# Gated cross-attention with routed experts: maxima by four heads up to batch 3, and the first batches' fronts regrouped

## What was changed

- The number of batches whose maxima go by quarters rises from 2 to 4. Their transposes get a wait for the routing that shares the bank `y_ps`, and the routing waits for them.
- For the later batches the first half is transposed between the two units of a slot, ScalarE copies the maxima between the slot's two exponentials, and each load has its own semaphore: four heads of scores wait for one load.
- Transposes and projections of batches 1 and 2 move ahead of the first slot, with their copies on ScalarE; the loop starts at slot -9, not -12.
- The Q stores of batch 0, half of its Q loads and its quarters are issued by ScalarE instead of SyncE.

```diff
-BY_QUARTER = 2
+BY_QUARTER = 4
-FIRST_SLOT = -12
+FIRST_SLOT = -9
...
-PLACED = {("store0", 1): -9, ("store1", 1): -8, ("store2", 1): -7, ("load_stack", 1): -6,
-          ("turn_xn", 2): -7, ("xnT", 2): -7, ("project_qk", 2): -6, ("qk", 2): -6,
-          ("part0", 2): -5, ("rest", 2): -4, ("part1", 2): -3, ("part2", 2): -2,
+PLACED = {("part2", 1): -8, ("store0", 1): -9, ("store1", 1): -8, ("store2", 1): -7, ("load_stack", 1): -6,
+          ("part0", 2): -6, ("rest", 2): -5, ("part1", 2): -4, ("part2", 2): -3,
...
# SyncE
-                                 mT[half][2 * HALF * r:2 * HALF * (r + 1), :]).then_inc(max_in[half], DMA)
+                                 mT[half][2 * HALF * r:2 * HALF * (r + 1), :]).then_inc(max_in[half][r], DMA)
...
-                    if b is not None and b < BY_QUARTER:
+                    if b is not None and 0 < b < BY_QUARTER:
                         load_quarter(b, q)
...
# ScalarE
             first_q()
+            for part in range(3):
+                store_first_q(part)
+            copy_xn(1)
+            act.wait_ge(parts_out[0], 3 * DMA)
+            act.wait_ge(stack_ones, 1)
+            for half in range(2):
+                load_first_q(half)
+            copy_qk(1)
             place_v(0)
+            copy_xn(2)
+            copy_qk(2)
...
                     exponentials(b, 2 * pair)
+                for half in range(2):
+                    m = due(slot, f"max{half}")
+                    if m is not None and m >= BY_QUARTER:
+                        copy_max(m, half)
+                if b is not None:
                     exponentials(b, 2 * pair + 1)
...
                         copy_quarter(b, q)
+                        if b == 0:
+                            load_quarter(q)
...
# TensorE
-                        if score_batch >= BY_QUARTER and s % 8 == 0:
-                            wait(pe, max_in[s // 8], score_batch - BY_QUARTER, 2, 2, DMA)
+                        if score_batch >= BY_QUARTER and s % 4 == 0:
+                            wait(pe, max_in[s // 8][s // 4 % 2], score_batch - BY_QUARTER, 1, 1, DMA)
...
+                    if i == 0 and max_batch is not None:
+                        turn_max(max_batch, 0)
...
                 wait(pe, quarter_ready, batch, q, 4)
+                wait(pe, kept_ready, batch - 3 if q < 3 else batch - 2)
...
                 else:
-                    pe.wait_ge(quarter_ready, 4 * BY_QUARTER)
+                    pe.wait_ge(bias_ready, 1)
+                if batch + 2 < BY_QUARTER:
+                    wait(pe, quarter_ready, batch + 2, 3, 4)
...
+                wait(pe, qk_ready, min(batch + 5, NB - 1))
+                wait(pe, v_ready, min(batch + 2, NB - 1))
...
                 if batch == 0 and k == 0:
+                    wait(pe, quarter_ready, BY_QUARTER - 1, 4, 4)
...
-            wait(pe, part0_ready, 0)
-            keep_busy(3)
+            for batch in (1, 2):
+                turn_xn(batch)
+                project_qk(batch)
+            keep_busy(4)
```

More of the change, by code:

```diff
@@ L206, in build @@
         stack_in = [[sem(f"stack_in{i}_{half}") for half in range(2)] for i in range(STACKS)]
-        max_in = [sem("max_in0"), sem("max_in1")]
+        max_in = [[sem(f"max_in{half}_{r}") for r in range(2)] for half in range(2)]
         quarter_in = [sem(f"quarter_in{q}") for q in range(4)]
@@ L283, in store_part, with store_first_k, load_first @@
                     sp.dma_start(dst, src).then_inc(parts_out[batch % 2], DMA)
[L285 to L303, removed]
+            def store_first_k(part):
+                slots = (slice(1, 6, 2), slice(2, 5, 2), slice(0, 1))[part]
+                dst = qk_scr[0][1, slots].rearrange("s d r p q -> (d r p) s q")
+                src = parts[0][:, part, 1, :].unsqueeze(1).broadcast_to(list(dst.shape))
+                sp.wait_ge(k0_split, (1, 3, 4)[part])
+                sp.dma_start(dst, src).then_inc(k0_out, DMA)
+            def load_first(t, half, r):
+                pairs = slice(half * HALF, (half + 1) * HALF)
+                src = qk_scr[0][t, :, :, r, pairs].rearrange("s d p q -> (s d) (p q)")
+                dst = stack[0][r * GROUP:r * GROUP + HROWS, t, pairs].rearrange("z p q -> z (p q)")
+                sp.dma_start(dst, src).then_inc(stack_in[0][half], DMA)
             def load_stack(batch):
@@ L349, in _ @@
             for part in range(3):
[L350 to L354, removed]
+                store_first_k(part)
+            sp.wait_ge(k0_out, 3 * DMA)
+            sp.wait_ge(stack_ones, 1)
+            for half in range(2):
+                for r in range(2):
+                    load_first(1, half, r)
+            sp.wait_ge(parts_out[0], 3 * DMA)
+            for half in range(2):
+                load_first(0, half, 0)
             for slot in range(FIRST_SLOT, LAST_SLOT):
@@ L549, in _ @@
             draw_rest()
+            fill_ones(1)
+            fill_ones(2)
             roots(1)
@@ L553, in _ @@
             norm1(2)
-            fill_ones(1)
+            fill_ones(3)
             for slot in range(FIRST_SLOT, LAST_SLOT):
@@ L566, in _ @@
                         split_max(b, half)
-                if slot in (-6, -4):
-                    fill_ones(2 if slot == -6 else 3)
                 b = due(slot, "part0")
@@ L682, in copy_max @@
                 wait(act, mT_mm, batch - BY_QUARTER, half + 1, 2)
-                wait(act, max_in[half], batch - BY_QUARTER - 1, 2, 2, DMA)
+                for r in range(2):
+                    wait(act, max_in[half][r], batch - BY_QUARTER - 1, 1, 1, DMA)
                 nc.scalar.copy(mT[half][:], front_b[0:4 * HALF, 0:SEQ]).then_inc(mT_ready, 1)
@@ L714, in copy_kept, with store_first_q, load_first_q, load_quarter @@
                 nc.scalar.copy(keptT[batch % 2 if batch < 7 else 2][:], front_b[0:BIAS_ROWS, 0:SEQ]).then_inc(keptT_ready, 1)
+            def store_first_q(part):
+                ready, slots = ((part0_ready, slice(0, 3)), (part1_ready, slice(3, 5)), (part2_ready, slice(5, 6)))[part]
+                dst = qk_scr[0][0, slots].rearrange("s d r p q -> (d r p) s q")
+                src = parts[0][:, part, 0, :].unsqueeze(1).broadcast_to(list(dst.shape))
+                act.wait_ge(ready, 1)
+                act.dma_start(dst, src).then_inc(parts_out[0], DMA)
+            def load_first_q(half):
+                pairs = slice(half * HALF, (half + 1) * HALF)
+                src = qk_scr[0][0, :, :, 1, pairs].rearrange("s d p q -> (s d) (p q)")
+                act.dma_start(stack[0][GROUP:GROUP + HROWS, 0, pairs].rearrange("z p q -> z (p q)"),
+                              src).then_inc(stack_in[0][half], DMA)
+            def load_quarter(q):
+                half, r = q // 2, q % 2
+                wait(act, quarter_ready, 0, q + 1, 4)
+                act.dma_start(stack[0][r * GROUP + HROWS:r * GROUP + SROWS, 0, half * HALF:(half + 1) * HALF, :],
+                              quarterT[q][:]).then_inc(quarter_in[q], DMA)
             first_k()
@@ L731, in _ @@
                         copy_quarter(b, q)
[L732 to L735, removed]
+                        if b == 0:
+                            load_quarter(q)
                 b = due(slot, "xnT")
-                if b is not None and b > 0:
+                if b is not None and b > 2:
                     copy_xn(b)
                 b = due(slot, "qk")
-                if b is not None and b > 0:
+                if b is not None and b > 2:
                     copy_qk(b)
@@ L1134, in project_v, with units @@
                 last.then_inc(v_mm, 1)
-            def units(peak_batch, peak_pair, score_batch, score_pair):
+            def units(peak_batch, peak_pair, score_batch, score_pair, max_batch):
                 for i in range(2):
@@ L1317, in _ @@
                 score_batch, score_pair = pair_of(slot, "scores")
-                units(peak_batch, peak_pair, score_batch, score_pair)
+                b = due(slot, "turn_max0")
+                units(peak_batch, peak_pair, score_batch, score_pair, b if b is not None and b >= BY_QUARTER else None)
                 b = due(slot, "turn_o")
@@ L1330, in _ @@
                     project_v(b)
[L1331 to L1334, removed]
+                b = due(slot, "turn_max1")
+                if b is not None and b >= BY_QUARTER:
+                    turn_max(b, 1)
                 b = due(slot, "locate")
```

## The computation

```python
x = x + tanh(g_xattn) * attention(layernorm(x), ctx, ctx)   # 8 batches x 256 tokens x 128, 16 heads of 8
#   scores = Q K^T / sqrt(8); attn = softmax(scores); out = attn V, projected by Wo
x = x + tanh(g_ffn) * experts(layernorm(x))
#   logits = xt @ wg; idx = argmax; 8 experts, capacity 256 tokens each, in order of the tokens
#   y = gate * (W[idx] xt + b[idx]) for the tokens kept
```

## Where the time went without the edit

| | |
|---|---|
| time, median of two runs | 198.6 us |
| profiled execution: time, span | 192.5 us, 190.8 us |
| mean granted TensorE clock | 0.973 of full speed |
| TensorE matmul busy | 160.7 us (84%) |
| VectorE busy | 136.3 us (71%) |
| GpSimd busy | 111.4 us (58%) |
| ScalarE busy | 101.6 us (53%) |
| 115.8 to 132.9 us (one batch): TensorE, VectorE, ScalarE busy | 16.14, 13.69, 10.88 of 17.10 us |
| 60.87 to 80.0 us: TensorE busy, granted clock | 16.39 of 19.13 us, 0.85 |

### Profiler output for the unedited kernel

One profiled execution on the slowest core, in us unless ns is written; L12 is line 12 of the kernel. 1 busy time (PEld: TensorE's weight loads), 2 busy tenths in 40 slices (PEclk: granted clock), 3 DMA queues, 4 the chain that ended last, 5 costly groups with the idle time before them and its releaser, 6 DMA issues.

```text
span 190.8 us, 4715 instructions
## 1 busy us (share of the span) xinstructions
PE 160.7 (84%) x1588; PEld 96.3 (51%) x1589; DVE 136.3 (71%) x344; ACT 101.6 (53%) x240; POOL 111.4 (58%) x232
## 2 busy tenths in 40 slices
PE   7867968777992998699979997997999799976864
PEld 2432324434551554366657675665666467742533
DVE  2788775683975479779858885986898562059895
ACT  2312354684953567686557575665765567521150
POOL 3585684194745474759686882457346453919800
PEclk9999996999997599999999999999999999999999
DMA  5465294734197607744561546203003001300002
GB/s 178 153 189 174 85 233 125 172 84 121 42 207 224 166 6 218 229 109 118 183 165 45 168 141 137 37 26 112 3 31 116 2 1 33 110 27 0 3 9 74
DMA packets 22294, 20.30 MB, mean 106 GB/s; under 512 B 2032, under 2 KB 17920, under 8 KB 22272
## 3 DMA queue, kind: packets, MB, share of 16 engines
q1 hardware_dynamic: 21408, 19.22, 36.7%
q10 hardware_dynamic: 864, 0.79, 1.3%
HBM read 12.51 MB, written 7.36 MB: 104 GB/s over the span
## 4 chain that ended last, share of the span: by engine, by line
PE 47%; DVE 14%; issue 7%; SPq 4%; DMA 2%; POOL 1%; ACT 1%; DVEq 0%; ACTq 0%; POOLq 0%
PE o_ps L1211 12%; PE peak_ps L1161 10%; PE y_ps L1295 8%; DVE negmax L856 6%; DMA stack<-mT 2%; PE st_ps L1171 2%; PE post_ps L1250 2%; PE post_ps L1224 2%; PE post_ps L1237 2%; PE front_ps L1122 2%; SPq L283 2%; PE post_ps L1244 1%; PE front_ps L1132 1%; PE post_ps L1231 1%; DVE sum L1035 1%
## 5 line engine op out<-in xcount | busy, mean ns | idle before, releaser
L856 DVE TENSOR_REDUCE negmax<-peak_ps 128x2 f32<-128x512 f32 x128 | 81.5, 684 | 26.5 <-PE peak_ps L1161 26.1
L689 ACT ACTIVATE probs<-st_ps 128x512 f32<-128x512 f32 x128 | 69.8, 596 | 45.0 <-PE st_ps L1171 44.8
L1161 PE MATMUL peak_ps<-stack 48*128 48x256 bf16 x256 | 41.8, 278 | 15.5 <-DVE negmax L856 6.3
L1171 PE MATMUL st_ps<-stack 50*128 50x256 bf16 x256 | 41.6, 279 | 0.0
L1161 PEld LDWEIGHTS peak_ps<-stack 48*128 48x128 bf16 x256 | 18.8, 95 | 38.4 <-DVE negmax L856 21.5
L1211 PE MATMUL o_ps<-probs,vaug 128*32 128x256 f32 x512 | 36.3, 400 | 0.0
L541 POOL TENSOR_TENSOR masked<-x2T,mask 128x512 f32<-128x512 f32 x24 | 27.7, 1157 | 2.3 <-DMA mask<-mask_scr 2.3
L1295 PE MATMUL y_ps<-weT,masked 128*128 128x128 f32 x192 | 26.3, 281 | 1.6 <-DVE res L930 1.6
L1295 PEld LDWEIGHTS y_ps<-weT,masked 128*128 128x128 f32 x192 | 23.2, 192 | 3.0 <-issue 2.8
L1171 PEld LDWEIGHTS st_ps<-stack 50*128 50x128 bf16 x256 | 18.8, 96 | 1.9 <-issue 1.0
L1211 PEld LDWEIGHTS o_ps<-probs,vaug 128*32 128x32 f32 x512 | 14.8, 112 | 9.2 <-issue 2.7
(11 more groups left out here) (161 smaller groups left out, 249.8 us busy)
## 6 DMA issues: line engine op xcount, KB each, us to landing
stack<-qk_scr SPq DMA_DIRECT2D x28, 192.0 KB, 4.1
qk_scr<-parts SPq DMA_DIRECT2D x16, 192.0 KB, 2.6
mask<-mask_scr SPq DMA_DIRECT2D x6, 512.0 KB, 3.8
qk_scr<-parts SPq DMA_DIRECT2D x16, 128.0 KB, 2.3
qk_scr<-parts SPq DMA_DIRECT2D x16, 64.0 KB, 1.9
x_sb<-in_x SPq DMA_DIRECT2D x6, 128.0 KB, 2.5
stack<-qk_scr SPq DMA_DIRECT2D x8, 96.0 KB, 2.4
out<-res SPq DMA_DIRECT2D x6, 128.0 KB, 2.0
```

The costliest lines, as they stand in the source:

```text
L689: nc.scalar.activation(probs[:, s], st_ps[s % 2][:], ACT.Exp, scale=SCALE).then_inc(exp_ready, 1)
L856: nc.vector.tensor_reduce(negmax[:, half, :, r, p], peak_ps[s % 2][:].rearrange("z (t k) -> z t k", t=TILES), axis=AX.X, op=ALU.max, negat ...
L1161: made = nc.tensor.matmul(peak_ps[s % 2][:, t * SEQ:(t + 1) * SEQ], stack[batch % STACKS][rows, 0, pair, t * P:(t + 1) * P], stack[batch % ...
L1171: made = nc.tensor.matmul(st_ps[s % 2][:, t * SEQ:(t + 1) * SEQ], stack[batch % STACKS][rows, 1, pair, t * P:(t + 1) * P], stack[batch % S ...
```

## Timing with the edit

Slower: a run takes 4.0% more time than it did.

The changed kernel took 200.17 us (median of 11 runs, 197.19 to 202.58). The kernel before, run beside it, took 195.74 us (median of 10, 190.08 to 203.24), not the 198.6 us of its two first runs. The ratio is 1.0405, 95% interval 1.0264 to 1.0547: slower. (It leaves out disturbed executions of both kernels, the profiled one of the changed kernel among them, so it isn't the quotient of the two medians, 1.023.) The forecast was 193.0 us, and faster.

A forecast was written before the change was run, and what follows sets the result against it. From 97 us on TensorE was taken to set the pace, busy 16.1 of 17.1 us per batch. Gains of 3.3 + 2.5 + 1 less 1 us made 5.8 us, giving 193.0 us, range 188.5 to 197.0.

The forecast's parts named there:

- The fronts push the first peaks by about 1 us, which the shorter slots return: Start: projections of batches 1 and 2, now ahead, delay first peaks about 1 us; shorter slots behind return it.
- 2.5 us from batches 2 and 3: First scores of batches 2 and 3: maxima by quarters remove both load waits, some 5 us, counted as 2.5.
- the late input of batch 5: Slot 14: batch 5's transposes need its late x and context, so TensorE would meet that wait 2 us later.
- about 1 us against it: Batches 2 and 3: eight quarter transposes instead of four halves, plus waits on the shared bank, cost about 1 us.
- About 3.3 us from batches 4 to 7: First scores of batches 4 to 7: earlier maxima and waiting for one load cover each batch's wait, about 3.3 us.
- 1 us from batch 0's quarters leaving SyncE: TensorE's 2.0 us wait for a quarter's load shrinks as batch 0's quarters leave SyncE: 1 us gained.
- The slower case that was named: Batch 2's fronts delay first peaks 3 us, shared bank stalls each quarter of batches 2 and 3: 201 us; slower 0.08.

The follow-up runs named there:

- both parts of the start put back: Changed kernel with GpSimd's memsets and the fronts of batches 1 and 2 as before, its slots and ScalarE's batch 0 loads kept: 197.67 us, ratio 1.0115.

## Afterwards

### Why the prediction was wrong

**The main cause lies in the start: two GpSimd memsets were moved beside VectorE's first work.** In the profiled execution the first scores came 6.4 us later (31.9 against 25.5 us), while the whole kernel lost 4% (ratio 1.0405); with the start as before and the rest of the change in place, the ratio was 0.9995. The memsets fill stacks 1 and 2 with ones, and a hunk that the list of changes and the excerpt of the diff leave out moved them ahead of the roots of batch 1. The kernel before with only those memsets moved took 198.24 us against 193.57, ratio 1.0306 (1.0232 to 1.038). VectorE's normalisation of batch 0 took 2.75 us there and in the changed kernel, 0.98 in the kernel before and in the changed kernel with the memsets put back; its cast took 1.95 to 2.28 us instead of 0.36. Both end within 0.3 us of the end of the memsets. TensorE, idle for 1.8 us meanwhile, then ran at 1.2 GHz: its granted clock from 9 to 23 us was 0.51 in the changed kernel and 1.00 before. The memsets alone account only for the beginning of that stretch: with nothing but them moved TensorE idled 2.2 us, and its clock from 9 to 23 us was 0.90; with them put back in the changed kernel it was 0.76. The long stretch at 1.2 GHz is seen only with both edits of the start. The prediction priced the listed parts of the change and passed over the memsets; no term of its sum holds them.

The Trainium skill, page "SBUF — State Buffer", section "Who interferes with whom", says that VectorE shares a port pair with GpSimd, that copies, casts and tensor_scalar can enter two-port modes, and that in such a mode whichever of the two engines issues first holds the pair for its whole instruction while the other blocks. The trace agrees that the blocking is whole (1.84 us of memsets; the normalisation took 1.8 us longer and the cast 1.6). It doesn't show which issued first: the held operation's record begins at 5.65 us, ahead of the memsets of the stacks at 6.13, and it didn't get in between them either. The page also says that a tensor_reduce doesn't contend. With the memsets put back in the changed kernel the trace agrees: a row maximum from 27.68 to 28.37 us, wholly beside a GpSimd memset, took 0.69 us, as its neighbours did (0.68).

**"The fronts push the first peaks by about 1 us, which the shorter slots return": wrong in size, and little of it came back.** With the memsets back, the changed kernel still took 197.32 us against 193.57 (ratio 1.0233), and its first peak stood at 19.86 us, 4.3 late. The fronts of batches 1 and 2 come ahead of the first peaks and bring their waits along: TensorE idled 2.38 us for GpSimd's normalisation of batch 1, where the kernel before ran seven fillers (matmuls whose results nobody reads), and 1.87 us for a ScalarE copy of batch 2 that is queued behind ScalarE's wait for the Q stores, and fell to 1.2 GHz. With filler matmuls in those gaps the clock stayed full and the first peak came at 17.87 us: 2.0 us of the 4.3 went with the clock, 2.3 are left for the order. Six more fillers, which the changed kernel has just ahead of the first peak, are part of that order: with the memsets back they ran from 17.64 to 19.93 us, while the loads that the peak needs had landed by about 17.0. No run took them out, so what that would give isn't shown. The shorter slots returned part of the delay at most: from batch 0's first scores to batch 1's it fell from 6.4 to 4.9 us in the changed kernel, and with the memsets back it rose from 3.4 to 4.0.

The costs of the memsets and of the fronts overlap, since both leave TensorE idle in the same stretch: the memsets alone cost 3.1% in the kernel before; fronts and ScalarE's loads cost about 2.4% (1.0233 with the memsets put back, 0.9995 with the start all as before); together they cost 4%, and putting back the fronts alone left 1.0361.

**"2.5 us from batches 2 and 3": failed.** With the part of the change that lies in the slots alone (quarters, earlier transposes and copies, one semaphore per load, the start as before), the kernel took 195.06 us against 193.57, ratio 0.9995 (0.9925 to 1.0065). The waits for the loads of maxima at batches 2 and 3 did go from the trace. But the late input of batch 5, which the prediction named, kept 2.02 and 0.42 us of the 3.40 us wait at batch 2, the transposes wait 0.91 us twice for the routing that shares their bank (1.8 us, where the sum set about 1 us against it for the waits and the transposes together), and TensorE ran at a granted 0.77 from 57.7 to 79.1 us. Batches 2 and 3 took 40.1 us instead of 36.5, and so took back the 3.7 us gained up to there.

**"About 3.3 us from batches 4 to 7": the mechanism was right.** The wait for the maxima fell from 0.99 to 0.30 us, and the batches whose period was 17.1 us take 16.3 in the kernel with the slots' part alone. Batches 4 to 6 gained 2.0 us there in all, and the drain lost 1.0; in the timed runs that can't be told from nothing, since batches 2 and 3 had left no lead.

**"1 us from batch 0's quarters leaving SyncE" has no run of its own.** TensorE's wait for a quarter's load, 2.0 us before, is gone from the trace of the changed kernel, but it was also down to 1.3 us with the slots' part alone. Batch 0 took 15.0 us instead of 16.5 in the changed kernel, but 14.4 with the slots' part alone, where SyncE still issues them; so it isn't shown that the move helped. The Trainium skill, page "DMA: Bandwidth & Descriptors", section "Issuing engines are not separate DMA queues", says that a second issuing engine saves issue time only. The trace is in line with that: with both parts of the start put back and ScalarE issuing batch 0's Q stores, these landed 2.2, 2.8 and 3.3 us after issue, no sooner than SyncE's K stores of the same sizes (2.1, 1.8 and 1.7).

**The slower case that was named** (fronts holding back the first peaks by 3 us and the shared bank stalling, 201 us) came near the measured 200.17 us partly by luck: the first peaks were held back (by 4.3 us with the memsets back), the bank stalled only twice, for 0.91 us each, and the memsets were missing from it. Slower deserved more than 8%.

**Left open.** Each start was read from one profiled execution (of the changed kernel one above its median, 201.43 us at a mean clock of 0.923), and executions of one kernel differ: the kernel before had granted clocks of 0.938 to 0.982 and spans of 189.5 to 195.7 us on one chip, the changed kernel 0.906 to 0.948 and 195.3 to 200.7. At nearly the same clock (0.946 to 0.948) the spans are 193.7 to 194.1 us (on two chips) and 195.3 to 195.8 us (196.0 with the memsets alone moved), so a good part of the 4% goes with the lower mean clock, of which only the start's share was read. Why the clock also fell more often later, at 85 to 95 and 180 to 190 us of the profiled execution, isn't shown; in the drain it fell as well in the kernel with the slots' part alone, and not in the changed kernel with the memsets back. Whether ScalarE's loads cost time by themselves is open too: with them left in and both parts of the start put back, the ratio was 1.0115 (0.9995 to 1.0236), and the first peak came 1.4 us later than in the kernel before.

### What to carry to other kernels

Price every hunk of a diff, the housekeeping first when it stands in a start where one chain feeds all engines: here two memsets on an engine with time to spare held VectorE's cast and normalisation until they were done, so look at what runs beside a memset before calling it free. Work moved ahead of the critical chain in an in-order engine takes its waits along, here ScalarE's wait for stores that held copies of other batches. When a wait of TensorE is taken away, look for the next one at the same place before counting the gain, and read the granted clock behind every idle stretch.

### What was not expected of the hardware

- Memsets of 0.95 us each on GpSimd held two VectorE operations until they were done: 2.75 us for two normalisations that take 0.98, 1.95 us for a cast that takes 0.36. In all eight profiled executions the second of the two normalisation operations ended 0.08 us behind the last of an unbroken row of GpSimd memsets (at 6.31 us in the kernel before, where only small ones run there, at 8.04 in the changed kernel). A memset of VectorE beside one of GpSimd's wasn't held (0.91 us at 13.39, as at 10.91, with the memsets put back).
- An idle stretch of 1.8 us in the start was followed by about 14 us of TensorE at 1.2 GHz (granted clock 0.51 from 9 to 23 us), with further gaps inside it; with the memsets alone moved, an idle stretch of 2.2 us was followed by a clock of 0.50 from 9 to 11 us and 1.00 from 13 us on. TensorE was busy from 11 to 13 us for 2.00 us there, for 1.15 in the changed kernel. In the changed kernel the six fillers ahead of the first peak took 2.71 us there, against 1.46 where fillers had filled the earlier gaps.
- The same program's span goes roughly with its mean granted clock: 189.5 us at 0.982, and 193.5 to 195.7 at 0.938 and 0.939, for the kernel before; a spread of 3% without any edit.
